# ScalarE empties part of a PSUM ring, a narrower mask product, channel scores two units behind

**Profile.** The page is one execution under the profiler, slowest core; times in us unless marked ns, Lnnn a source line. Parts: engine busy times, 40 slices in busy tenths (PEclk is TensorE's granted clock), DMA queues, the critical chain, the costliest instruction groups (busy, mean ns, idle before and its releaser), DMA issues. The chain is left out here.

```text
span 952.1 us, 16308 instructions
## 1 busy us (share of the span) xinstructions
PE 691.4 (73%) x5714; PEld 379.4 (40%) x5714; DVE 678.3 (71%) x1929; ACT 431.2 (45%) x656; POOL 364.5 (38%) x540
## 2 busy tenths in 40 slices
PE   5888999989999899989976433887327771178870
PEld 3543444334334434434414322554226660045540
DVE  5997999989999899988924678453156678865430
ACT  3715777766777577766773220222214430012220
POOL 6853222222222322222221003787643050067865
PEclk9957999999999999989989556899867796579996
DMA  4631111121112201121005551344230051014432
GB/s 111 218 114 35 35 40 42 54 78 35 47 47 71 70 29 43 43 90 36 13 13 158 179 173 42 67 89 73 26 96 1 1 155 55 0 40 73 92 53 22
DMA packets 64722, 63.29 MB, mean 66 GB/s; under 512 B 7291, under 2 KB 53381, under 8 KB 64645
## 3 DMA queue, kind: packets, MB, share of 16 engines
q1 hardware_dynamic: 53380, 53.89, 17.8%
q0 software_dynamic: 11264, 8.40, 6.6%
HBM read 35.40 MB, written 26.48 MB: 65 GB/s over the span
## 5 line engine op out<-in xcount | busy, mean ns | idle before, releaser
L882 DVE TENSOR_REDUCE blockmax<-ps 128x4 f32<-128x512 f32 x576 | 359.7, 683 | 42.5 <-PE ps L1433 20.8
L1253 ACT ACTIVATE probs<-ps 128x1024 f32<-128x1024 f32 (+3 forms) x384 | 292.1, 809 | 139.8 <-PE ps L1469 133.5
L1433 PE MATMUL ps<-ka,qa 48*128 48x256 bf16 (+3 forms) x960 | 202.1, 307 | 15.0 <-DVE blockmax L882 10.4
L574 POOL TENSOR_SCALAR_AFFINE_SELECT probs<-probs 128x512 f32<-128x512 f32 x128 | 81.0, 634 | 275.2 <-ACT probs L1253 275.2
L1485 PE MATMUL ps<-probs,vaug 128*32 128x512 f32 (+3 forms) x1536 | 168.5, 511 | 10.4 <-ACT probs L1253 6.4
L1469 PE MATMUL ps<-qa,ka 51*128 51x512 bf16 (+3 forms) x768 | 152.0, 338 | 1.7 <-ACT probs L1253 1.4
L745 POOL DMA_INDIRECT probs<-xn_dram,idx x64 | 62.2, 971 | 144.2 <-issue 85.2
L1469 PEld LDWEIGHTS ps<-qa,ka 51*128 51x128 bf16 x768 | 47.1, 94 | 135.1 <-ACT probs L1253 106.3
L1437 PE MATMUL ps<-halves_cut,halves_id 64*128 64x128 bf16 x512 | 98.9, 226 | 0.0
L1433 PEld LDWEIGHTS ps<-ka,qa 48*128 48x128 bf16 x960 | 82.3, 97 | 35.9 <-DVE blockmax L882 31.5
L1439 PE MATMUL ps<-halves_cut,halves_id 64*128 64x64 bf16 x512 | 87.8, 194 | 0.0
(11 more groups left out here) (256 smaller groups left out, 1033.6 us busy)
## 6 DMA issues: line engine op xcount, KB each, us to landing
o_dram<-osum SPq DMA_DIRECT2D x16, 256.0 KB, 2.0
xn_dram<-probs SPq DMA_DIRECT2D x16, 256.0 KB, 2.7
qa<-q_dram SPq DMA_DIRECT2D x32, 96.0 KB
ka<-k_dram SPq DMA_DIRECT2D x32, 96.0 KB
V<-wp_dram SPq DMA_DIRECT2D x8, 384.0 KB, 3.1
AO<-wp_dram SPq DMA_DIRECT2D x8, 384.0 KB, 3.2
X<-in_L_attn_a_x_dram SPq DMA_DIRECT2D x4, 512.0 KB, 7.0
qa<-q_dram SPq DMA_DIRECT2D x32, 64.0 KB
```

What stands on the lines that cost most here:

```text
L574: return gp.affine_select(out=out, in_=out, pattern=pattern, base=base, channel_multiplier=mult, compare_op=op, fill=fill)
L882: dve.tensor_reduce(blockmax[c][:, maxima_at(c, n):maxima_at(c, n) + 4], bank.rearrange("p (k c) -> p k c", k=4), AX.X, ALU.max).then_inc( ...
L1253: act.activation(probs[t % NP][:, 2 * pr:2 * pr + 2, off:512], ps[:, 2 * pr:2 * pr + 2, off:512], ACT.Exp, scale=SCALE).then_inc(exp_ok, 1)
L1433: ins = pe.matmul(bank[:, at * P:(at + k) * P], qa[par][mine, jp, qb * P:(qb + 1) * P], ka[par][mine, jp, kb * P:(kb + k) * P], start=True ...
```

**Old kernel.**

| | before |
|---|---|
| median of 3 runs (lowest, highest) | 956.87 us (954.29, 960.46) |
| the profiled execution's own time | 953.85 us |
| its span | 952.1 us |
| busy PE, DVE, ACT, POOL | 691.4, 678.3, 431.2, 364.5 us |
| block maxima on VectorE, L882 | x576, 359.7 us, mean 683 ns |
| idle of VectorE ahead of them | 42.5 us |
| exponentials on ScalarE, L1253 | x384, 292.1 us; idle ahead 139.8 us |
| window 80 to 440 us (360 us): busy PE, DVE, ACT, POOL | 323.3, 321.0, 248.5, 102.3 us |

**Task.**

```python
x = x + attn_a(layernorm(x))     # scores over tokens, causal, softmax, values, output product
x = x + ffn(layernorm(x))        # 8 experts, each takes its top tokens, output added back
x = x + attn_b(layernorm(x))
x = x + ffn(layernorm(x))

# attn_a, per head
scores = einsum('bhqd,bhkd->bhqk', q, k) / sqrt(8)
scores = where(causal, scores, -inf)
out = softmax(scores) @ v

# attn_b: mp_normalize over the 8 values of a head; scores are channel by channel
q = mp_normalize(q, axis=(3,)); k = mp_normalize(k, axis=(3,))
scores = einsum("bnsh,bnsk->bnhk", q, k / sqrt(S))
```

**Change tried.** ScalarE copies the items "m" from the ring, and the items "y" of all batches but the last. What it copied of "y", GpSimd adds to X at the sixth unit, and VectorE takes the statistics at the ninth. A second semaphore counts what ScalarE has emptied. The mask's first product covers the first 64 columns of the block, the second, with its own operands, the last 64. The channel scores of unit s-2 stand behind the projections of unit s, with three buffers in place of two.

```diff
+def emptied_by_scalar(item):
+    return item[0] == "m" or item[0] == "y" and item[1] < B - 1
...
             def load_m(g, c):
-                sp.wait_ge(ring_free, NUMBER['m', g, c] + 1)
+                sp.wait_ge(ring_moved, COUNT['m', g, c])
...
+            def add_y(b):                                       # GpSimd
+                for c in range(2):
+                    gp.wait_ge(y_out, 2 * b + c + 1)
+                    xs = X[:, b * KB + 4 * c:b * KB + 4 * c + 4, :].rearrange("p n c -> p (n c)")
+                    gp.tensor_tensor(xs, xs, yout[c][:], ALU.add).then_inc(y_added, 1)
...
+                    if t == 6 and g % 4 == 1 and g > 1:
+                        add_y(g // 4 - 1)
...
-            def max_item(bank, g, c):                           # VectorE
-                reached(dve, m_in[c], M_IN * g)
-                dve.tensor_copy(msplit[c][:], bank[0:48, 0:64].bitcast(BF16)).then_inc(ring_free, 1)
...
             def run_items(row):
                 for item in row:
+                    if emptied_by_scalar(item):
+                        continue
...
+                    if t == 9 and g % 4 == 1 and g > 1:
+                        b = g // 4 - 1
+                        for c in range(2):
+                            dve.wait_ge(y_added, 2 * b + c + 1)
+                            token_stats(b * KB + 4 * c, 4)
...
+            def take_out(row):                                  # ScalarE
+                for item in row:
+                    if not emptied_by_scalar(item):
+                        continue
+                    number = NUMBER[item]
+                    bank = ps[:, RING + number % NRING, :]
+                    act.wait_ge(ring_full, number + 1)
+                    if item[0] == "m":
+                        g, c = item[1:]
+                        reached(act, m_in[c], M_IN * g)
+                        act.activation(msplit[c][:], bank[0:48, 0:64].bitcast(BF16), ACT.Copy).then_inc(ring_moved, 1)
+                    else:
+                        b, c = item[1:]
+                        reached(act, y_added, 2 * b + c - 1)
+                        act.activation(yout[c][:], bank, ACT.Copy).then_inc(ring_moved, 1)
+                        act.wait_ge(ring_moved, COUNT[item])
+                        act.nop().then_inc(y_out, 1)
...
                         act.activation(probs[t % NP][:, 2 * pr:2 * pr + 2, off:512],
                                        ps[:, 2 * pr:2 * pr + 2, off:512], ACT.Exp, scale=SCALE).then_inc(exp_ok, 1)
+                    take_out(ROWS[g][t])
...
                     if diag:                                    # TensorE, scores
                         last = (at + k - 1) * P
-                        pe.matmul(bank[:, last:last + P], halves_id[low:low + 64, 0:P], halves_cut[low:low + 64, :],
+                        pe.matmul(bank[:, last:last + 64], halves_id[low:low + 64, 0:P], halves_cut[low:low + 64, 0:64],
                                   start=False, stop=False)
-                        ins = pe.matmul(bank[:, last + 64:last + P], halves_id[low:low + 64, 64:64 + P],
-                                        halves_cut[low:low + 64, 0:64], start=False, stop=True)
+                        ins = pe.matmul(bank[:, last + 64:last + P], low_id[low:low + 64, :], low_cut[low:low + 64, :],
+                                        start=False, stop=True)
...
-                    reached(pe, ring_free, number - NRING + 1)
+                    if number >= NRING:
+                        before = ITEMS[number - NRING]
+                        pe.wait_ge(ring_moved if emptied_by_scalar(before) else ring_free, COUNT[before])
...
-                reached(act, cs_ps, u - 1)
-                act.activation(qkn[h][:, :, 0, :],
+                reached(act, cs_ps, u - 2)
+                act.activation(qkn[u % 3][:, :, 0, :],
...
                 queries_and_keys(s)
-                if s > 0:
-                    channel_scores(s - 1)
+                if s > 1:
+                    channel_scores(s - 2)
             through_output(0)
+            channel_scores(2 * B - 2)
             channel_scores(2 * B - 1)
```

More of the change, by code:

```diff
@@ L119 @@
 LAST_ROW = [("y", B - 1, 0), ("y", B - 1, 1)]
-NUMBER = {item: n for n, item in enumerate(FIRST_ROW + [i for rows in ROWS for row in rows for i in row] + LAST_ROW)}
+ITEMS = FIRST_ROW + [i for rows in ROWS for row in rows for i in row] + LAST_ROW
+NUMBER = {item: n for n, item in enumerate(ITEMS)}
+def emptied_by_scalar(item):
+    return item[0] == "m" or item[0] == "y" and item[1] < B - 1
+COUNT = {}
+for item in ITEMS:
+    COUNT[item] = 1 + sum(emptied_by_scalar(i) == emptied_by_scalar(item) for i in COUNT)
 TOTAL = len(NUMBER)
@@ L138, in hybrid_kernel @@
     cut_low = sb("cut_low", [P, 64], BF16)
+    low_id, low_cut = sb("low_id", [P, P], BF16), sb("low_cut", [P, 64], BF16)
     ones_row = sb("ones_row", [1, 512])
@@ L181, in hybrid_kernel @@
     aoT = [sb(f"aoT{h}", [P, 512]) for h in range(2)]
+    yout = [sb(f"yout{c}", [P, 512]) for c in range(2)]
     arena = {"V": V, "AO": AO, "p0": probs[0], "p1": probs[1], "p2": probs[2], "p3": probs[3]}
@@ L275, in hybrid_kernel @@
     taken["p0"] = 0
-    qkn = [over_a("p0", [4, 2, D]) for h in range(2)]
+    taken["p1"] = 0
+    qkn = [over_a(("p0", "p0", "p1")[i], [4, 2, D]) for i in range(3)]
     ss = [sb(f"ss{h}", [P, P]) for h in range(2)]
@@ L314, in hybrid_kernel @@
     qk_in, m_in = [sem(f"qk_in{i}") for i in range(NQ)], [sem(f"m_in{c}") for c in range(2)]
-    ring_full, ring_free = sem("ring_full"), sem("ring_free")
+    ring_full, ring_free, ring_moved, y_out, y_added = (
+        sem(n) for n in ("ring_full", "ring_free", "ring_moved", "y_out", "y_added"))
     st_full, exp_ok, cut_ok, pv_ok, v_staged = (sem(n) for n in ("st_full", "exp_ok", "cut_ok", "pv_ok", "v_staged"))
@@ L579, in _ @@
             gp.memset(halves_cut[:, 0:64], 0.0)
-            gp.memset(halves_cut[:, 64:P], NEG)
+            gp.memset(low_id[:, 0:64], 0.0)
             gp.memset(cut_low[:], 0.0)
@@ L589, in _ @@
             link(gp.memset(cut_low[0:64], 0.0))
-            gp.tensor_tensor(halves_cut[:, 0:64], halves_cut[:, 0:64], cut_low[:], ALU.add).then_inc(gp_const, 1)
+            link(gp.tensor_tensor(halves_cut[:, 0:64], halves_cut[:, 0:64], cut_low[:], ALU.add))
+            gp.tensor_copy(low_id[:, 64:P], halves_id[:, 0:64])
+            link(gp.tensor_copy(low_cut[:], halves_cut[:, 0:64]))
+            for last in (63, 127):
+                keep(low_id[:, 0:64], [[0, 64]], -last, 1, op=ALU.not_equal, fill=1.0)
+                link(keep(low_id[:, 64:P], [[0, 64]], -last, 1, op=ALU.not_equal, fill=0.0))
+                ins = keep(low_cut[:], [[0, 64]], -last, 1, op=ALU.not_equal, fill=NEG)
+                if last == 63:
+                    link(ins)
+            ins.then_inc(gp_const, 1)
             def pads(i):
@@ L894, in row_maxima, with y_item @@
                 ins.then_inc(negmax_ok, 1)
-            def max_item(bank, g, c):
-                reached(dve, m_in[c], M_IN * g)
-                dve.tensor_copy(msplit[c][:], bank[0:48, 0:64].bitcast(BF16)).then_inc(ring_free, 1)
-            def y_item(bank, b, c, number):
+            def y_item(bank, b, c):
                 xs = X[:, b * KB + 4 * c:b * KB + 4 * c + 4, :].rearrange("p n c -> p (n c)")
                 dve.tensor_tensor(xs, xs, bank, ALU.add).then_inc(ring_free, 1)
-                dve.wait_ge(ring_free, number + 1)
+                dve.wait_ge(ring_free, COUNT["y", b, c])
                 token_stats(b * KB + 4 * c, 4)
@@ L916, in run_items @@
                         if n == NT[c] - 1:
-                            row_maxima(g, c, number + 1)
-                    elif item[0] == "m":
-                        max_item(bank, *item[1:])
+                            row_maxima(g, c, COUNT[item])
                     else:
-                        y_item(bank, *item[1:], number)
+                        y_item(bank, *item[1:])
             run_items(FIRST_ROW)
@@ L1125, in scaled_keys @@
                 keys = ps[:, 2 + 2 * h:4 + 2 * h, :].rearrange("p a (m s k d) -> p (a m) s k d", m=2, s=2, d=DH)[:, :, 1]
-                dve.tensor_tensor(qkn[h][:, :, 1, :].rearrange("p n (k d) -> p n k d", d=DH), keys,
+                dve.tensor_tensor(qkn[u % 3][:, :, 1, :].rearrange("p n (k d) -> p n k d", d=DH), keys,
                                   qkrec[:].rearrange("p n (k o) -> p n k o", o=1).broadcast_to([P, 4, H, DH]),
@@ L1245, in o_copy @@
                 act.activation(osum[g % 2][:], ps[:, OB, :], ACT.Copy).then_inc(o_sb, 1)
+            def take_out(row):
[15 more added lines that the diff above has]
+                        act.nop().then_inc(y_out, 1)
+            take_out(FIRST_ROW)
             def group(g):
@@ L1687, in channel_scores @@
                 for n in range(4):
-                    ins = pe.matmul(ps[:, CSB[g], b * P:(b + 1) * P], qkn[h][:, n, 0, :], qkn[h][:, n, 1, :],
```

(1 more changed line is left out.)

**Effect.** Slower: a run takes 1.0% more time than it did.

| | before | after |
|---|---|---|
| median of 7 runs each (lowest, highest) | 956.31 us (952.07, 960.46) | 966.16 us (961.28, 971.43) |
| ratio, 95% interval | | 1.0102, 1.0078 to 1.0126 |
| the profiled execution's own time; its span | 953.85; 952.1 us | 961.28; 959.3 us |
| granted clock of TensorE over the span | 0.871 | 0.852 |
| busy PE, DVE, ACT, POOL | 691.4, 678.3, 431.2, 364.5 us | 696.9, 671.5, 441.2, 373.5 us |

The account below looks back on a forecast made before the run. VectorE and TensorE were taken to pace each other through three PSUM banks in the sequence attention. Gains of 1, 4, 2 and 6 us sum to 13 of 956.87, giving 944 us, 8 chances in 10 between 935 and 956.

Parts of the forecast that it names:

- The mask: Mask's first product, 128 to 64 columns: at most 16 us of TensorE time, 2 us counted, from shorter VectorE waits behind diagonal blocks.
- The output products of three batches: Sequence attention, batches whose output passes through the ring: VectorE loses six additions of 0.69 us, statistics only later; 4 us.
- The copies of the maxima: Sequence attention: VectorE loses 30 copies of 0.21 us but then stands longer for TensorE; 1 us for all.
- VectorE's load: Sequence attention: VectorE taken as busy 97% of most slices, its block maxima still waiting 42.5 us in all for TensorE.
- The channel scores: Channel attention: with scores two units behind, TensorE need not stand for normalized keys; 1.5 us for each of four slow steps, 6 us.
- The way it might end slower: ScalarE, in order, frees banks late and delays exponentials 0.5 us per group: about 968 us; slower by over 1%: 0.09.

**Why the prediction was wrong.**

The forecast was 944 us, range 935 to 956; the kernel takes 966.16 us, 1.0102 times as long as before. The main cause is TensorE's clock in the attention over tokens. In the traces that stage spends about 51 us at 1.2 GHz, the lower of the clock's two levels (the other is 2.4), after the change and 17 us before, and is 13.0 us longer. Over the whole program the runs of the changed kernel have a mean clock of 0.843 to 0.852 of full speed; 25 runs of the kernel before have 0.857 to 0.874. Two parts of the change bring that about, and each was forecast as a gain. The stage goes through 16 groups of four heads; a plain group is one with neither an output product nor the reciprocals of a batch, and each trace has seven of them to compare.

- **The mask.** The forecast took the saving of at most 16 us of TensorE time, of which 2 us reach the end, and nothing else. At full clock that was even low: a plain group of 25.44 us fell to 25.16, 0.28 us, which would be 4.5 us over 16 groups. The step that failed is the silent one, that TensorE's clock stays what it was. With the narrow mask alone the kernel took 967.93 us, 11 us more than before, and four of seven plain groups lost the clock (28.23 us in place of 25.16 at 0.88). With the first product widened to 128 columns by zeros, and all else as changed, it took 958.72 us, 7.4 us less than the changed kernel, and no plain group lost the clock; with the old mask 958.27. So the narrower product is shown to cost the time, by way of the clock. What TensorE did before a fall: at the start of a group it stands for the split of the maxima and works 1.07 us of 2.00, before the change 1.26. The 1.07 precede groups that keep the clock as well as groups that lose it; what decides between them the runs do not show. The Trainium skill, page "TensorE: Matmul & The Clock Gate", Part 1, says of the clock that "the default state is throttled, and activity releases the throttle". The trace agrees as to the release: from 134 to 136 us TensorE is busy throughout at a clock of 0.50, and in the next 2 us the clock is 0.98. The Trainium skill, same page, section "A second HAM failure mode: psum-queue depth-cycling", tells of an engine that pauses briefly and often between groups of matmuls, so that its clock goes back and forth. The traces agree as to the back and forth, with nine stretches at the lower clock between 130 and 500 us after the change and three before; but the pause at the start of a group is much the same in both, 1.24 and 1.16 us in one that was compared.

- **The output products of three batches.** The forecast gave 4 us for six additions of 0.69 us that VectorE no longer makes, in a stretch without idle time. The step that failed is that VectorE's time there reaches the end. The maxima right ahead of the first addition had stood 1.63 to 2.99 us for TensorE in each batch, so TensorE set the pace, and the work removed only became a wait: in the changed kernel with the old mask put back VectorE stands 1.31 and 0.84 us for TensorE where the additions were, and makes up the statistics later. At full clock such a group takes 30.16 us with ScalarE and 29.91 to 30.00 with VectorE, so the additions gave nothing; and TensorE ran longer at the lower clock in these groups, up to 35.96 us at 0.81. The three together take 91.2 us before, 89.7 when ScalarE takes only the maxima, and 97.5 to 103.3 in all other kernels, that with the narrow mask alone among them. Giving ScalarE these products on top of the maxima cost 8.8 us by the medians (962.93 against 954.09) and some 6 us by the ratios to the kernel before. Not all of that is in these groups: with the maxima alone the clock fell in the groups just ahead of them, and the six groups together took 175.2 us, against 181.1 and 176.1 in two kernels with the products as well and 171.6 before. Why the clock stays low longer with the products on ScalarE is open: at full clock TensorE's busy time in such a group is much the same, 25.5 us of 30.16 against 25.2 of 30.00.

- **The copies of the maxima.** Counted as 1 us for 30 of them (there are 32), because VectorE stands for TensorE right behind them. Borne out: VectorE's wait grew from 0.55 to 0.65 us, plain groups take 25.43 us with ScalarE and 25.44 with VectorE, and the kernel with this alone took 954.09 us, 0.9979 of before, which the interval (0.9950 to 1.0009) cannot tell from no change. VectorE's load was read too high on the way: in a plain group it is busy 23.34 us of 25.44, 92% and not 97%.

- **The channel scores.** Counted as 6 us, 1.5 us for each of four slow steps, by the step of 6.88 us that should fall to 3.85. The mechanism was right, and the size was too high. Steps became 3.63 to 3.74 us, but only two slow steps in the middle and the last step became shorter; the first, of 6.53 us, and one of 5.7 us stayed. And the step of 6.88 us had a mean clock of 0.75; other kernels with the old order take 5.05 to 5.12 us for it at full clock. Two kernels that differ in nothing else are 4.7 us apart, and from the first of the eight units' copies to the last it takes 30.4 us with the new order and 34.5 with the old. The stage is 7.0 us shorter in the traces of before and after, some 3 us of it by that clock.

- **The way it might end slower** was named with 968 us, close to the time measured, but with another mechanism: ScalarE in order delaying exponentials by 0.5 us per group, which over 16 groups makes 8 us and 965, not 968. No plain group shows that at full clock, so the nearness of the number is luck.

The parts, each as the difference of two kernels, one built on the other: maxima -1.9 us, output products +8.1 (each against the kernel before of its own series), channel scores -4.7, narrow mask +7.9 (966.16 - 958.27), in all +9.4 where 9.9 was measured. That they add up is by construction and tests nothing. The runs of one kernel scatter by some 10 us, so each part is good to a few us, and the parts need not be independent: the narrow mask in the kernel before cost 11 us.

**What to carry to other kernels.**

Before taking work from TensorE where it already waits for other engines, look at its granted clock by group, and price the case that it falls: here saving 0.28 us per group cost 1.4 to 3 us in each group that fell. Where VectorE and TensorE pace each other, work taken from one in a stretch that the other limits becomes a wait, and may cost more than it saved. A wider product that adds only zeros can undo such a loss: here it gave back 7.4 us, to 958.72 us, though no gain over the kernel before.

**What was not expected of the hardware.**

Streaming more columns made the program faster: the same kernel with 64 columns of zeros more per diagonal block took 958.72 us in place of 966.16, with 269 us at the lower clock in place of 296. A group of four heads (one without an output product or a batch's reciprocals) takes 25.16 us at full clock; 26.55 us at a mean clock of 0.94 and 28.24 at 0.88 mean that 3.2 and 6.8 us at the lower level cost 1.4 and 3.1 us, a little under half of their length. The falls are not in the same groups from kernel to kernel, and the runs of one kernel differ by some 10 us with the clock: of 25 runs of the kernel before, the fastest at 952.93 us had a mean clock of 0.869 and the slowest at 962.06 had 0.857.
